# Four groups of two heads for the relative-position term of the first attention, and new PSUM banks for its products

## What was changed

The relative-position term goes through DRAM in four groups of two heads where it went in two groups of four: four tiles, four DRAM scratches, four transfers each way per unit. The SyncE list issues the skewed read of a group behind the write of the next group. GpSimd adds the mask by group of two heads, and does it between its two query subtractions for groups 2 and 3. The banks of K go from 2 for all four blocks to 0, 2, 0, 1, those of the eight G from 1 and 0 in turn to 1, 2, 1, 2, 1, 1, 1, 2. In the diff, K block `i` and G block `i` take `banks[k][i % len(banks[k])]`.

```diff
@@ -115,7 +115,7 @@
     Layer(0, 64, C, WIDE,
           {(0, 0): "Q", (0, 1): "V", (1, 1): "TV", (2, 0): "WV", (2, 1): "G", (3, 0): "G", (4, 0): "GK", (4, 1): "G",
            (5, 0): "GK", (5, 1): "G", (6, 0): "K", (6, 1): "G", (7, 0): "G", (7, 1): "K"},
-          {"K": [2], "V": [1, 2, 0], "Q": [0], "T": [0], "W": [1], "G": [1, 0]}, {"Q_own": 0, "Q_position": 1, "Q_content": 6, "split": 3}),
+          {"K": [0, 2, 0, 1], "V": [1, 2, 0], "Q": [0], "T": [0], "W": [1], "G": [1, 2, 1, 2, 1, 1, 1, 2]}, {"Q_own": 0, "Q_position": 1, "Q_content": 6, "split": 3}),
     Layer(1, 64, KEYS1, [(0, KEYS1)],
           {(0, 0): "Q", (0, 1): "K", (1, 1): "V", (3, 0): "T", (5, 0): "W"},
           {"Q": [0], "V": [0], "W": [1], "K": [1], "T": [1]}, {"Q_sum": 4, "K_sum": 6, "split": 6}),
@@ -174,7 +174,7 @@
         mtot = sb("maxtotal", [T, UH])
         rowsum, ctxsum = sb("rowsum", [P, KT]), sb("ctxsum", [P, KT, B])
         summed, sum_kept = nc.alloc_semaphore("a0_summed"), nc.alloc_semaphore("a0_sum_kept")
-        Gs = [sb(f"relpos{g}", [T, 4, NR]) for g in range(2)]
+        Gs = [sb(f"relpos{g}", [T, 2, NR]) for g in range(4)]
     if n == 1:
         Kn = [sb(f"keys{p}", [P, 4, L.ncols]) for p in range(2)]
         qf = [sb(f"queries{p}", [P, UH, T]) for p in range(2)]
@@ -238,9 +238,9 @@
         qown = sig("qown", W_N, 2)
         qlo = sig("qlo", W_N, 4)
         khi_done = sig("khi", W_N, 4)
-        g_out = [sig(f"g_out{g}", W_N, 1, 16) for g in range(2)]
-        b_in = [sig(f"b_in{g}", W_N, 1, 16) for g in range(2)]
-        b_add = [sig(f"b_add{g}", W_N, 1) for g in range(2)]
+        g_out = [sig(f"g_out{g}", W_N, 1, 16) for g in range(4)]
+        b_in = [sig(f"b_in{g}", W_N, 1, 16) for g in range(4)]
+        b_add = [sig(f"b_add{g}", W_N, 1) for g in range(4)]
     split_hi, split_lo = (nc.alloc_semaphore(f"a{n}_{k}") for k in ("split_hi", "split_lo"))
     if n in (1, 2):
         ot_hi = sig("ot_hi", W_O, 1)
@@ -589,13 +589,13 @@
                 dve.tensor_tensor(seg[npar][:, :], src[0:T, 4 * T:4 * T + 2 * UH], W["ce"][:, npar, :], ALU.add).then_inc(done["Q"].sem, 1)
             if k == "G":
                 dve.wait_ge(aux_mm["G"].sem, aux_mm["G"].at(u, i))
-                if i % 4 == 0:
-                    dve.wait_ge(g_out[i // 4].sem, g_out[i // 4].at(u - 1))
+                if i % 2 == 0:
+                    dve.wait_ge(g_out[i // 2].sem, g_out[i // 2].at(u - 1))
                 if i == 0:
                     dve.wait_ge(done["Q"].sem, done["Q"].at(u))
-                dve.scalar_tensor_tensor(Gs[i // 4][:, i % 4, :], W["segm"][:, :], de[npar][:, i:i + 1], src[0:T, 0:NR],
+                dve.scalar_tensor_tensor(Gs[i // 2][:, i % 2, :], W["segm"][:, :], de[npar][:, i:i + 1], src[0:T, 0:NR],
                                          ALU.mult, ALU.add).then_inc(done["G"].sem, 1)
             if k == "K" and n == 0:
@@ -644,8 +644,8 @@
                     dve.wait_ge(pt_mm.sem, pt_mm.at(u - 1))
                 if n >= 2:
                     dve.wait_ge(m_in[par], 16 * j + 16)
-            if n == 0 and i % 4 == 0:
-                dve.wait_ge(b_add[i // 4].sem, b_add[i // 4].at(u - 1))
+            if n == 0 and i % 2 == 0:
+                dve.wait_ge(b_add[i // 2].sem, b_add[i // 2].at(u - 1))
             dst, m = S[par][:, i, 0:L.keys], mx[par][:, i:i + 1]
             src = ac[i % 2][0:T, 0:L.keys]
             other = {0: lambda: dst, 1: lambda: W["mask"][:, :], 2: lambda: mask[par][:, :], 3: lambda: mask[par][:, :]}[n]()
@@ -957,8 +957,21 @@
         def add_mask(u, par, g):
             pool.wait_ge(b_in[g].sem, b_in[g].at(u))
-            s = S[1 - par][:, 4 * g:4 * g + 4, 0:C]
-            pool.tensor_tensor(s, s, W["cmask"][:, None, :].to_broadcast([T, 4, C]), ALU.add).then_inc(b_add[g].sem, 1)
+            s = S[1 - par][:, 2 * g:2 * g + 2, 0:C]
+            pool.tensor_tensor(s, s, W["cmask"][:, None, :].to_broadcast([T, 2, C]), ALU.add).then_inc(b_add[g].sem, 1)
+        def queries_low(u, par, s):
+            full, own, lo = ((qpf, qpo, Lp), (qcf, qco, Lc[1 - par]))[s]
+            pool.wait_ge(qown.sem, qown.at(u, s))
+            if s == 0:
+                pool.wait_ge(aux_mm["G"].sem, aux_mm["G"].at(u - 1))
+            else:
+                pool.wait_ge(ac_mm.sem, ac_mm.at(u - 1))
+            for r in (1, 0):
+                rr = slice(64 * r, 64 * r + 64)
+                pool.tensor_tensor(lo[rr, r:UH:2, :], full[rr, :, :], own[rr, :, :].bitcast(F32), ALU.subtract).then_inc(qlo.sem, 1)
         def rotation_tables(u, j):
@@ -979,28 +992,24 @@
             if n == 0:
                 if starts(u):
                     pool.wait_ge(setup, 1)
+                earlier = runs((0, UNITS - 1), u)
+                if earlier:
+                    add_mask(u - 1, 1 - par, 2)
                 if runs(W_N, u):
-                    for s, (full, own, lo) in enumerate(((qpf, qpo, Lp), (qcf, qco, Lc[1 - par]))):
-                        pool.wait_ge(qown.sem, qown.at(u, s))
-                        if s == 0:
-                            pool.wait_ge(aux_mm["G"].sem, aux_mm["G"].at(u - 1))
-                        else:
-                            pool.wait_ge(ac_mm.sem, ac_mm.at(u - 1))
-                        if s == 0:
-                            pool.wait_ge(b_add[0].sem, b_add[0].at(u - 1))
-                        for r in (1, 0):
-                            rr = slice(64 * r, 64 * r + 64)
-                            pool.tensor_tensor(lo[rr, r:UH:2, :], full[rr, :, :], own[rr, :, :].bitcast(F32), ALU.subtract).then_inc(qlo.sem, 1)
+                    pool.wait_ge(b_add[2].sem, b_add[2].at(u - 1))
+                    queries_low(u, par, 0)
+                    pool.wait_ge(qlo.sem, qlo.at(u, 1))
+                if earlier:
+                    add_mask(u - 1, 1 - par, 3)
+                if runs(W_N, u):
+                    pool.wait_ge(b_add[3].sem, b_add[3].at(u - 1))
+                    queries_low(u, par, 1)
                     pool.wait_ge(qlo.sem, qlo.at(u, 3))
-                if runs((0, UNITS - 1), u):
-                    add_mask(u - 1, 1 - par, 1)
                 if starts(u) or (par == 1 and runs((0, UNITS - 3), u)):
                     split_low(j)
                 if runs(W_N, u):
                     add_mask(u, par, 0)
+                    add_mask(u, par, 1)
             if n != 0 and starts(u):
                 pool.wait_ge(setup, 1)
                 split_low(-1)
@@ -1046,6 +1055,15 @@
             sp.dma_start(tokens[:, 0:2, :], whole).then_inc(tokens_in, 16)
             sp.dma_start(tokens[0:C - 2 * CT, 2, :], rest).then_inc(tokens_in, 16)
+        def skewed(u, npar, g):
+            sp.wait_ge(g_out[g].sem, g_out[g].at(u))
+            if runs(W_W, u):
+                sp.sem_inc(sp_gate, 1)
+                sp.wait_ge(pt_mm.sem, pt_mm.at(u, 2 * g + 1))
+            skew = bass.AP(tensor=io["gscr"][g].tensor, offset=io["gscr"][g].offset + T - 1,
+                           ap=[[2 * NR - 1, T], [NR, 2], [1, C]])
+            sp.dma_start(S[npar][:, 2 * g:2 * g + 2, 0:C], skew).then_inc(b_in[g].sem, 16)
         def step(u, j, par):
             npar = 1 - par
             if starts(u):
@@ -1117,19 +1135,14 @@
                 sp.wait_ge(done["W"].sem, done["W"].at(u))
                 sp.dma_start(dst, Yout[:, :]).then_inc(batch_sem["y_out"], 16)
             if n == 0 and runs(W_N, u):
-                for g in range(2):
+                for g in range(4):
                     sp.wait_ge(b_in[g].sem, b_in[g].at(u - 1))
                     sp.sem_inc(sp_gate, 1)
-                    sp.wait_ge(done["G"].sem, done["G"].at(u, 4 * g + 3))
+                    sp.wait_ge(done["G"].sem, done["G"].at(u, 2 * g + 1))
                     sp.dma_start(io["gscr"][g], Gs[g][:, :, :]).then_inc(g_out[g].sem, 16)
-                    sp.wait_ge(g_out[g].sem, g_out[g].at(u))
-                    if runs(W_W, u):
-                        sp.sem_inc(sp_gate, 1)
-                        sp.wait_ge(pt_mm.sem, pt_mm.at(u, 4 * g + 3))
-                    skew = bass.AP(tensor=io["gscr"][g].tensor, offset=io["gscr"][g].offset + T - 1,
-                                   ap=[[4 * NR - 1, T], [NR, 4], [1, C]])
-                    sp.dma_start(S[npar][:, 4 * g:4 * g + 4, 0:C], skew).then_inc(b_in[g].sem, 16)
+                    if g > 0:
+                        skewed(u, npar, g - 1)
+                skewed(u, npar, 3)
         loop(sp, step)
         if n == 0:
@@ -1971,7 +1984,7 @@
     rs, rs_rows = dram("ctx_rs", (B, CP)), dram("ctx_rs_rows", (CT, B, NCT))
     sums, memv = dram("ctx_sums", (KT, P, B)), dram("mem_values", (B, 1024))
     segscr = dram("seg_skew", (T, NR))
-    relpos = [dram(f"relpos_skew{g}", (T, 4, NR)) for g in range(2)]
+    relpos = [dram(f"relpos_skew{g}", (T, 2, NR)) for g in range(4)]
     y = dram("attn_out", (B, T, H))
     x = [dram(f"x_{n}", (B, T, H)) for n in range(3)]
     xT = [dram(f"x_normT_{n}", (B, H, T)) for n in range(3)]
```

## The computation

```python
def _rel_shift(x, klen):
    b, n, q, r = x.shape
    x = x.reshape(b, n, r, q)[:, :, 1:, :].reshape(b, n, q, r - 1)
    return x[:, :, :, :klen]
q = jnp.einsum('bqh,hnd->bqnd', content_stream, Wq)
k = jnp.einsum('bch,hnd->bcnd', context, Wk)
v = jnp.einsum('bch,hnd->bcnd', context, Wv)
r = jnp.einsum('brh,hnd->brnd', position_encoding, Wr)
ac = jnp.einsum('bqnd,bcnd->bnqc', q + content_bias, k)
bd = _rel_shift(jnp.einsum('bqnd,brnd->bnqr', q + position_bias, r), k.shape[1])
ef = jnp.einsum('bqnd,snd->bnqs', q + segment_bias, segment_encoding)
ef = jnp.where(segment_matrix[:, None], ef[..., 1:], ef[..., :1])
scores = (ac + bd + ef) / jnp.sqrt(jnp.float32(D))
scores = scores - NEG * content_mask
probs = jax.nn.softmax(scores, axis=-1)
attn = jnp.einsum('bnqc,bcnd->bqnd', probs, v)
attn_out = jnp.einsum('bqnd,hnd->bqh', attn, Wo)
```

## Where the time went without the edit

| | before |
|---|---|
| median of 3 runs | 5643.67 us |
| the profiled execution, its time / its span | 5652.87 us / 5651.1 us |
| TensorE matmul busy, whole span | 5100.3 us (90%) |
| VectorE / ScalarE / GpSimd busy, whole span | 65% / 58% / 21% |
| stretch 500 to 1500 us (first attention): TensorE, VectorE, ScalarE, GpSimd busy | 912.64, 664.41, 613.56, 387.61 us |
| the same stretch: granted TensorE clock, DMA share | 1.00, 0.35 |
| stretch 1900 to 2000 us: GpSimd busy | 0.00 us |

### One profiled run, no edit

How to read it: one execution, slowest core, us unless ns; L and a number is a source line. 1 busy time by engine, 2 the same in 40 slices (tenths; PEclk the granted TensorE clock), 3 DMA queues, 4 the chain that set the end, 5 groups by cost and what they waited for, 6 DMA issues and landing times. The chain is left out here.

```text
span 5651.1 us, 129864 instructions
## 1 busy us (share of the span) xinstructions
PE 5100.3 (90%) x38469; PEld 4723.0 (84%) x38469; DVE 3698.4 (65%) x10523; ACT 3249.5 (58%) x9089; POOL 1165.1 (21%) x836
## 2 busy tenths in 40 slices
PE   6999999999999786999997979999997989999999
PEld 4878888888878686888887869999997978898898
DVE  4666666666666564677766657878786656555555
ACT  3666666666666453444444457777774346666665
POOL 2333333333333100112110012222220000000000
PEclk7999999999999897999998989999998989999999
DMA  3333333333333312222222132222221111111111
GB/s 109 106 101 105 104 106 101 105 103 106 104 106 103 106 39 60 64 66 63 64 66 57 46 92 73 74 74 73 77 70 47 39 44 40 46 40 42 42 42 32
DMA packets 335041, 414.66 MB, mean 73 GB/s; under 512 B 109382, under 2 KB 318401, under 8 KB 334913
## 3 DMA queue, kind: packets, MB, share of 16 engines
q1 hardware_dynamic: 332912, 408.77, 25.9%
q10 hardware_dynamic: 2000, 4.26, 0.2%
HBM read 234.19 MB, written 127.56 MB: 64 GB/s over the span
## 5 line engine op out<-in xcount | busy, mean ns | idle before, releaser
L470 PE MATMUL a_ps<-a_values,a_probsT 121*100 121x64 f32 (+2 forms) x10240 | 1182.1, 245 | 95.8 <-DVE a_probsT L674 77.3
L470 PEld LDWEIGHTS a_ps<-a_values,a_probsT 121*100 121x100 f32 (+1 forms) x10240 | 1099.0, 169 | 189.0 <-DVE a_probsT L674 107.3
L800 ACT ACTIVATE a_scores<-a_scores,a_expbias 100x361 f32<-100x361 f32 (+1 forms) x2048 | 1115.2, 546 | 178.4 <-DVE a_expbias L667 96.6
L455 PE MATMUL a_ps<-w_ident,a_scores 100*121 100x100 f32 (+1 forms) x5120 | 860.3, 266 | 6.1 <-ACT a_scores L800 3.2
L455 PEld LDWEIGHTS a_ps<-w_ident,a_scores 100*121 100x121 f32 (+1 forms) x5120 | 779.8, 186 | 36.7 <-ACT a_scores L800 20.6
L653 DVE CUSTOM_DVE_ANT_0 a_scores<-a_ps,a_mask 100x361 f32<-100x361 f32 x1024 | 543.7, 531 | 253.3 <-PE a_ps L439 206.5
L976 POOL TENSOR_TENSOR a_src_lo<-a_src,a_src_hi 128x724 fp32r<-128x724 f32 (+1 forms) x128 | 192.9, 1507 | 2002.2 <-ACT a_src_hi L905 2001.8
L911 ACT COPY a_probsT<-a_ps 121x300 f32<-121x300 f32 (+1 forms) x1024 | 374.1, 365 | 398.1 <-PE a_ps L455 393.6
L961 POOL TENSOR_TENSOR a_scores<-a_scores,w_cmask 100x1444 f32<-100x1444 f32 x128 | 386.0, 3015 | 946.5 <-DMA a_scores<-relpos_skew 944.7
L674 DVE COPY a_probsT<-a_ps 121x300 f32<-121x300 f32 (+1 forms) x1024 | 422.4, 412 | 225.0 <-PE a_ps L455 224.9
L316 PE MATMUL a_ps<-a_src_hi,w_wk_hi 128*128 128x362 f32 x896 | 332.9, 372 | 164.3 <-DVE a_kstack L604 137.4
(11 more groups left out here) (249 smaller groups left out, 12396.9 us busy)
## 6 DMA issues: line engine op xcount, KB each, us to landing
relpos_skew<-a_relpos SPq DMA_DIRECT2D x128, 718.8 KB
a_scores<-relpos_skew SPq DMA_DIRECT2D x128, 564.1 KB
a_src<-in_ctxT SPq DMA_DIRECT2D x96, 361.0 KB, 3.3
a_rope_swapped<-a_rope_raw SPq DMA_DIRECT2D x512, 50.0 KB
a_ctx_v<-in_ctxT SPq DMA_DIRECT2D x64, 361.0 KB, 3.1
a_rope_kswapped<-a_rope_kraw SPq DMA_DIRECT2D x256, 50.0 KB
a_rope_kswapped<-a_rope_kraw SPq DMA_DIRECT2D x256, 45.1 KB
attn_out<-a_yout SPq DMA_DIRECT2D x96, 100.0 KB
```

The lines of the kernel that those rows point to most:

```text
L455: mm = pe.transpose(ptb[i % 2][0:cn, t * T:(t + 1) * T], S[wpar][:, i, c0:c0 + cn], W["ident"][0:T, 0:T])
L470: mm = pe.matmul(out, PT[i % 2][0:cn, t * T:(t + 1) * T], v, start=(t == 0), stop=(t == last))
L800: act.activation(s, s, ACT.Exp, bias=nb[wpar][:, i:i + 1], scale=1.0, accum_out=sums[wpar][:, i:i + 1]).then_inc(probs.sem, 1)
```

## Expected

The prediction took TensorE to bound the first attention: 2.4 us less 0.4 us is 2.0 us per unit, less a quarter 1.5 us, by 63 units 95 us, so 5549 us, with a range of 5505 to 5605 us.

## Measured

The edit saved 2.5% of the run time.

The kernel after takes 5502.54 us (median of 4 runs, 5502.32 to 5510.62), the kernel before beside it 5648.76 us (median of 4): ratio 0.9753, 95% interval 0.9738 to 0.9768.

A forecast was written before the change was run, and what follows sets the result against it.

The forecast's parts named there:

- the key blocks' wait for one another: First attention, TensorE: K blocks sharing one bank wait for the previous block's subtraction; 2.1 us per unit, removed by new banks.
- VectorE's wait for GpSimd's mask: First attention: four groups remove this 39.7 us in 35 waits; counted as nothing, since TensorE shows no idle time behind it.
- K1's wait comes back in part at G5: First attention, TensorE: G5 now shares a bank with G4, which VectorE reads late; costs some 0.4 us per unit.
- V0, now in K3's bank, should just be in time: First attention, TensorE: V0 now follows K3, whose subtraction should just be over; no cost counted.
- GpSimd's shorter mask ahead of the context's low part: First attention: should remove TensorE's wait for the low part of the context from GpSimd, 0.3 us per unit.
- A quarter was taken off: First attention's summed gain: 2.0 us per unit cut to 1.5 us, since VectorE, pressed harder, will hold TensorE elsewhere.

The follow-up runs named there:

- the short mask and two groups: The kernel before, old banks and two groups of four heads kept, with the mask added to 2 of its 361 columns only: 5618.12 us, ratio 0.9948.

## Afterwards

### Why the prediction was right in direction and too small in size

The main cause of the measured 146 us: before, the first attention was held by two things at once, at nearly the same time per unit (one batch and 8 heads, 28.6 us). One was TensorE's list with its three waits of a key block for its bank, 28.3 us per unit where it bound alone; the other, 28.6 to 28.9 us, was a loop that leads from the readout of the fourth position product (G3) through DRAM and GpSimd's mask to the first score of the next unit, and from there over TensorE back to G3. The banks lower the first, the groups the second. With the banks alone the kernel took 5663.0 us against 5646.43 us before (ratio 1.0032), with the groups alone 5614.56 us (0.9937), with both 5502.54 us (0.9753). With the banks and 2 of the mask's 361 columns in place of the groups it took 5497.76 us (0.9733): what the groups bring in the first attention is that the mask is there in time, not their size. Below, K0 to K3 are the key blocks, G0 to G7 the position products, V0 the first value block, Q the query block and T the transposes of the attention output, in a unit's order on TensorE.

**Nearly all of TensorE's idle time was taken to be the key blocks' wait for one another: right, and mis-sized.** The wait is gone in the kernel after. It was put at 2.1 us per unit, from the idle times of the profile (73.8 us in 35 units). By the starts of TensorE's instructions it was 2.9 us: 0.9, 1.2 and 0.5 us beyond the gap without a wait, and another 0.1 us before the second matmul behind a wait, twice. The idle time leaves out that matmuls in flight still count as busy while the next one cannot start, so it is not the most that can be given back.

**VectorE's wait for GpSimd's mask was put at nothing, as TensorE shows no idle time behind it: wrong, and this is the step that failed.** In the kernel before VectorE waited for the mask in 35 of 35 units, 39.7 us in all. That TensorE hardly waited behind it (2.9 us in 9 waits at T) told only that its own K waits, later in the unit, filled the same time. With the banks alone T waited for VectorE 61.8 us in 35 units, and the 2.9 us per unit that the K waits had cost came back: 1.7 us there (2.19 us from the transposes of the second head to T, 0.48 us before), 0.9 us at G5, and 0.6 us in instructions behind T at a lower clock. Without the groups the forecast of 5549 us would have missed by 114 us and in direction. The sum came out as near as it did by luck, because the change held the part that was counted as nothing. The loop could have been read in the kernel before by following it step by step: score 0 started 0.25 us after the end of the mask's addition in each of 35 units, and T at most 0.27 us, 0.08 us in the mean, after the readout of Q. With the groups alone T started 0.63 us after it, and in the kernel after 0.90 us.

**K1's wait comes back in part at G5, 0.4 us per unit: right in place, short in size.** G5 waits for G4's readout in every unit, 18.6 us in 37 waits, 0.5 us each; by the starts of the instructions 0.7 us.

**V0, now in K3's bank, should just be in time: right.** TensorE reaches V0 with no wait in any unit of the stretch.

**GpSimd's shorter mask ahead of the context's low part removes TensorE's 0.3 us per unit: wrong.** TensorE's wait for the low part rose from 10.2 us in 18 waits to 20.1 us in 19. GpSimd's list and SyncE's transfers in the kernel after, one unit, timeline:

```profile
1005.19 0.27 SPq L1142 DMA_DIRECT2D relpos_skew<-a_relpos  x1
1005.64 4.08 SPq L1065 DMA_DIRECT2D a_scores<-relpos_skew  x2
```

```profile
1010.75 1.61 POOL L961 TENSOR_TENSOR a_scores<-a_scores,w_cmask 100x722 f32<-100x722 f32 x1 [3.30 <-DMA a_scores<-relpos_skew]
1012.61 2.15 POOL L974 TENSOR_TENSOR a_qp_lo<-a_qp,a_qp_own 64x400 fp32r<-64x400 f32 x2 [0.25 <-POOL a_scores L961]
1014.83 1.61 POOL L961 TENSOR_TENSOR a_scores<-a_scores,w_cmask 100x722 f32<-100x722 f32 x1
1016.67 2.16 POOL L974 TENSOR_TENSOR a_qc_lo<-a_qc,a_qc_own 64x400 fp32r<-64x400 f32 x2 [0.23 <-POOL a_scores L961]
1018.99 1.74 POOL L989 TENSOR_TENSOR a_src_lo<-a_src,a_src_hi 128x724 fp32r<-128x724 f32 x1 [0.16 <-POOL a_qc_lo L974]
```

The mask of group 2 is shorter, but it now stands ahead of both query subtractions, and the read of its group is issued only behind the write of group 3, so it lands 3.0 us after score 0 (1007.75). Everything behind it moves back: the low part ends at 1020.73, and K0 starts at 1020.87 after waiting 1.02 us. With the banks and the short mask in the old order the same wait is 5.8 us in the stretch. With the groups alone, in the new order, it is 7.5 us in 18 waits: the mask of group 2 starts 2.0 us after score 0 there and 2.9 us in the kernel after (means). So the new order costs this only together with the new banks, which shorten the way from G3 to the next score 0.

**A quarter was taken off, since VectorE would hold TensorE elsewhere: wrong.** Apart from G5 there is no such hold; VectorE's wait for scores from TensorE grew, from 90.2 to 125.9 us of the stretch. With the 2.0 us per unit left whole, by 63 units, the sum would have been 126 us; the first attention's own gain, from its first G to its last, is 133 us in the traces, the filling of the pipeline included.

**What stays open.** Some 17 us of the 150 us between the traces lie behind the first attention. 10.6 of them are in the stretch from the second attention's first raw Q to the third's first mask load, 1070.0 us before and 1059.4 us after; it is 1059.7 us with the groups alone and 1070.1 us with the banks alone, and with the short mask and two groups 1069.9 us, or 1068.7 us with the banks too. So it goes with the groups, though no line of that stretch was changed, and a third of what the groups alone bring comes from there; why stays open. It also means that the short mask gives more than the groups inside the first attention: from its first to its last G that one takes 1667.5 us with banks and short mask, and 1683.9 us in the kernel after.

**The size of the transfers.** In the kernel before the write of a group (719 KB) lands 5.6 us after its issue (mean of 70). In the kernel after the write of group 0 (359 KB), with hardly another transfer of the position term beside it, lands after 3.6 us, and that of group 3, beside the read of group 2 (282 KB), after 4.2 us (means of 38). Half the bytes save some 2 us, so some 1.5 us do not shrink with them (an estimate from 5.6 and 3.6 us). DMA's share goes from 0.35 to 0.40 of the stretch, by unit from 10.0 to 10.6 us, and nothing waits for it but GpSimd. The Trainium skill, "DMA: Bandwidth & Descriptors", section "Rules for kernel authors", advises to coalesce many small transfers into one large one, and to issue a DMA early and wait for its semaphore late. The trace agrees that a transfer has a fixed part. Here the second rule outweighs the first, as a mask that is there ahead of the first score is worth more than the 0.6 us of DMA time.

### What to carry to other kernels

A wait that occurs in every round of a pipelined loop, however short and on whatever engine, is a sign of a closed loop: follow the way from that point round to itself, through DRAM and all, and look at each step whether it starts as soon as the one before it ends. The steps add up to the period whatever the bound is, as waits are among them; it is where no step stands slack that the loop is a bound, even when the busiest engine shows other waits, and taking those away only moves them. Where two bounds stand at one height, each half of a change measures as little or as a loss (here 32 us won and 17 us lost, against 146 us for both); test them together before one is thrown away.

### What the runs showed of the hardware

With the banks alone TensorE's granted clock was 0.97 in most stretches of 50 us, where it is 1.00 in the kernel before. It fell behind the longer wait at T: TensorE's last instructions before it began at 508.22 us and it then stood idle for 1.82 us, T began at 510.51 us, and in the 3 us from 512 us the granted clock was 0.56, close to the lower level of 1.2 GHz, before it was 1.00 again from 515 us. All 14 falls between 500 and 1500 us began 0.1 to 1.3 us behind the start of T, after 1.7 to 2.4 us of idle time; the kernel before, where T waits for 0.4 us at most, has none there. Not every such wait did it: 21 others, of 1.1 to 2.3 us, did not, and behind the one at 1030.63 us (2.04 us) the clock stayed 1.00. The falls cost 0.6 us per unit, from T on, and this is where this kernel is slower than the one before, though its way from G3 through DRAM to score 0 is no longer. The Trainium skill, "TensorE: Matmul & The Clock Gate", section "HAM oscillation — how this bites in real kernels", describes this pattern, a gap in TensorE's work, a wait for a DMA of some 3 to 5 us in its example, after which the next burst starts at half rate. The trace agrees in kind, with shorter gaps: after an idle time of 1.82 us the granted clock was 0.56.
